# A two-layer transformer block on one core: opening's VectorE work in another order, last step and last rows re-staged

### What does this kernel compute?

```python
# layer 0
nx = ada_rmsnorm(x, cond, w_norm1, ...)
q, k, v = nx @ wq + bq, nx @ wk + bk, nx @ wv + bv
q, k = rope(q), rope(k)
probs = softmax(q k^T / sqrt(16))
x = x + (probs v) @ wo + bo
nx = ada_rmsnorm(x, cond, w_norm2, ...)
x = x + (gelu(nx @ w_gate) * (nx @ w_up)) @ w_down
# layer 1
h = sln(x, cond)                      # gamma * layernorm + beta
q, k, v = split(h @ Wqkv^T + bqkv)
att = softmax(q k^T) / sqrt(256)
h1 = (att v) @ Wp^T + bp + x
return sln(h1, cond) + h1
```

### Which lines change?

Opening: the maxima of jobs 0, 1 and 2 go ahead of other VectorE work (the second network's constants, the scaling of job 3, the low halves of q and k of job 3, the addition for job 0); the turn of job 3, its scaling on ScalarE and the projection of job 0 go one slot later; half of a weight subtraction goes three slots later; the load of the last weights is issued behind the stack of job 3. Last step: it gets a sequence of its own, in which the transposed scores are issued two slots ahead of the sums (`pv`), and job 62's projection is made in two halves around the last sum. Last rows: normalisation, turn, high and low halves, projection and addition of job 63 are done for 128 rows at a time, and the last shift is done by VectorE instead of GpSimd.

```diff
--- before.py
+++ after.py
@@ -227,6 +227,8 @@
 
         def bank_number(j, name):
 
+            if name == "out" and j == JOBS - 2:
+                return 2
             if name == "q1" and j < OPENED:
                 return 1
             if name == "V":
@@ -376,10 +378,44 @@
                                   probs[:, g % 2, k, h, :], start=k == 0, stop=k == TT - 1, skip_group_check=True)
                 last.then_inc(n.pv_made, 1)
 
+            def last_step():
+                j = JOBS - 1
+                scores_t(j, 0)
+                scores_t(j, 1)
+                pv(j - 1, 3)
+                max_turn(j, 1)
+                scores_t(j, 2)
+                scores_t(j, 3)
+                o_turn(j - 1)
+                pv(j, 0)
+                scores_t(j, 4)
+                scores_t(j, 5)
+                turn_attn(j - 1)
+                pv(j, 1)
+                scores_t(j, 6)
+                scores_t(j, 7)
+                pv(j, 2)
+                project_out_half(j - 1, 0)
+                pv(j, 3)
+                project_out_half(j - 1, 1)
+
+            def last_rows():
+
+                j = JOBS - 1
+                o_turn(j)
+                for tt in range(TT):
+                    wait(pe, n.o_normed, j, 1, tt + 1)
+                    for t in range(KT):
+                        last = turn(s_bank[tt][:, t * P:(t + 1) * P], attn[:, tt, t * P:(t + 1) * P])
+                    last.then_inc(n.a_turned, 1)
+                for tt in range(TT):
+                    wait(pe, n.a_low, j, 1, tt + 1)
+                    project_out_half(j, tt)
+
             def o_turn(j):
                 wait(pe, n.o_taken, j, 4, 4)
                 for tt in range(TT):
-                    o = take_bank(j, f"o{tt}", n.o_normed, j + 1)
+                    o = take_bank(j, f"o{tt}", n.o_normed, j + 1 + (tt if j == JOBS - 1 else 0))
                     for g in range(4):
                         last = turn(o[:, g * P:(g + 1) * P], oT[:, g, tt * P:(tt + 1) * P])
                     last.then_inc(n.o_turned, 1)
@@ -442,13 +478,25 @@
                 wait(pe, n.a_low, j, 1, 1)
                 if j == B:
                     pe.wait_ge(w1_low, 3)
-                o = take_bank(j, "out", n.res_added, j + 1)
                 for tt in range(TT):
-                    c = slice(tt * P, (tt + 1) * P)
-                    last = exact(o[:, tt * D:(tt + 1) * D], [((ath[:, k, c], atl[:, k, c]),
-                                                             (w(wh[0], k, 768, 1024), w(wl[0], k, 768, 1024)))
-                                                            for k in range(KT)])
-                last.then_inc(n.out_made, 1)
+                    project_out_half(j, tt)
+
+            def project_out_half(j, tt):
+                if j == JOBS - 2:
+                    wait(pe, n.a_low, j, 1, 1)
+                if j == JOBS - 1:
+                    o = t_bank[tt]
+                elif tt == 0:
+                    o = take_bank(j, "out", n.res_added, j + 1)
+                else:
+                    o = bank(j, "out")
+                at = 0 if j == JOBS - 1 else tt * D
+                c = slice(tt * P, (tt + 1) * P)
+                last = exact(o[:, at:at + D], [((ath[:, k, c], atl[:, k, c]),
+                                                         (w(wh[0], k, 768, 1024), w(wl[0], k, 768, 1024)))
+                                                        for k in range(KT)])
+                if tt == TT - 1 or j == JOBS - 1:
+                    last.then_inc(n.out_made, 1)
 
             def ffn_in(j, o, p, w_h, w_l, made):
                 for f in range(2):
@@ -556,6 +604,7 @@
                     weigh(1, sl)
                     if sl == 0:
                         max_turn(0, 1)
+                    if sl == 1:
                         turnA(3)
                     if sl == 3:
                         project_qk(3, 0)
@@ -576,6 +625,7 @@
                         turn_attn(0)
                     if sl == 4:
                         max_turn(2, 0)
+                    if sl == 5:
                         project_out(0)
                     if sl == 6:
                         turnA(4)
@@ -670,8 +720,10 @@
             third_step()
             for i in range(SHARED, SHORT):
                 long_step(i)
-            for i in range(SHORT, LAST_ITERATION + 1):
+            for i in range(SHORT, JOBS):
                 short_step(i)
+            last_step()
+            last_rows()
 
 
         @block.vector
@@ -851,6 +903,47 @@
                 for tt in range(TT):
                     V.tensor_scalar(x_ffn[:, tt, :], x_ffn[:, tt, :], rstd[1][:, tt:tt + 1], None, ALU.mult)\
                      .then_inc(n.scaled_row, 1)
+
+            def last_rows():
+                j = JOBS - 1
+                first = bank_number(j, "o0")
+                for tt in range(TT):
+                    o = d_banks[:, first + tt, :].rearrange("p (h c) -> p h c", c=32)
+                    wait(dve, n.o_turned, j, 2, tt + 1)
+                    V.reciprocal(rc[:, tt * H:(tt + 1) * H], o[:, :, HD]).then_inc(n.rc_made, 1)
+                    wait(dve, n.rc_made, j, 1, tt + 1)
+                    V.scalar_tensor_tensor(out=attn[:, tt, :].rearrange("p (h c) -> p h c", c=HD), in0=o[:, :, 0:HD],
+                                           scalar=D ** -0.5,
+                                           in1=rc[:, tt * H:(tt + 1) * H].unsqueeze(2).broadcast_to([P, H, HD]),
+                                           op0=ALU.mult, op1=ALU.mult).then_inc(n.o_normed, 1)
+                add_res(j - 1)
+                for tt in range(TT):
+                    part = slice(tt * P, (tt + 1) * P)
+                    wait(dve, n.a_high, j, 1, tt + 1)
+                    V.tensor_tensor(atl[:, :, part], s_bank[tt][:, 0:KT * P].rearrange("p (t n) -> p t n", t=KT), ath[:, :, part].bitcast(F32),
+                                    ALU.subtract).then_inc(n.a_low, 1)
+                sumsB(j - 1)
+                moments(j - 1, 1, n.msB, False)
+                gainB(j - 1)
+                wait(dve, n.res_loaded, j, 16, 16)
+                wait(dve, n.scaledB, j - MIDS, 2, 2)
+                wait(dve, n.shifted, j - MIDS - B, 1, 1)
+                for tt in range(TT):
+                    wait(dve, n.out_made, j, 1, tt + 1)
+                    V.tensor_tensor(mid_of(j)[:, tt, :], t_bank[tt][:, 0:D], x_res[:, tt, :],
+                                    ALU.add).then_inc(n.res_added, 1)
+                    if tt == 0:
+                        wait(dve, n.rstdB, j - 1, 1, 1)
+                    wait(dve, n.res_added, j, 1, tt + 1)
+                    V.bn_stats(st6[1][:, tt, :], mid_of(j)[:, tt, :]).then_inc(n.msB, 1)
+                moments(j, 1, n.msB, False)
+                gainB(j)
+                wait(dve, n.gs_loaded[j % 2], (j - B) // 2, 16, 16)
+                wait(dve, n.out_stored[j % 2], (j - B) // 2 - 1, 16, 16)
+                wait(dve, n.shifted, j - 1 - B, 1, 1)
+                V.tensor_tensor(out_of(j), mid_of(j), gs_of(j)[:, 1:2, :].broadcast_to([P, TT, D]), ALU.add).then_inc(n.shifted, 1)
+                for tt in range(TT):
+                    last_finish(tt)
 
             def last_finish(tt):
                 j = JOBS - 1
@@ -944,13 +1037,14 @@
                 for sl in range(SLOTS):
                     maxima(1, sl)
                     if sl == 0:
-                        low_half(1, 0)
+                        scaleA(3)
                     if sl == 1:
                         times_cos(2, 0)
                     if sl == 2:
                         norm_lowA(3)
                     if sl == 3:
                         qk_lower(2, 0)
+                        low_half(1, 0)
                     if sl == 4:
                         times_cos(2, 1)
                     if sl == 5:
@@ -965,21 +1059,20 @@
                         times_cos(3, 0)
                     if sl == 1:
                         norm_o(0)
-                    if sl == 2:
+                    if sl == 3:
                         qk_lower(3, 0)
-                    if sl == 3:
                         times_cos(3, 1)
                         attn_low(0)
                     if sl == 4:
                         sumsA(4)
                         moments(4, 0, n.msA, True)
+                    if sl == 5:
+                        qk_lower(3, 1)
                         dve.wait_ge(gs_stored, 16)
                         add_res(0)
-                    if sl == 5:
+                    if sl == 6:
                         sumsB(0)
-                        qk_lower(3, 1)
                         scaleA(4)
-                    if sl == 6:
                         moments(0, 1, n.msB, True)
                     if sl == 7:
                         scaleB(0)
@@ -1071,8 +1164,6 @@
                             hid_lower(i - 4, 3)
                         elif on(i + 1):
                             norm_lowA(i + 1)
-                        if i == JOBS:
```

(67 more changed lines are left out.)

### Where does the old version spend its time?

One profiled execution on the slowest core, in us unless ns is written; L12 is line 12 of the kernel. 1 busy time (PEld: TensorE's weight loads), 2 busy tenths in 40 slices (PEclk: granted clock), 3 DMA queues, 4 the chain that ended last, 5 costly groups with the idle time before them and its releaser, 6 DMA issues.

```text
span 1816.3 us, 45205 instructions
## 1 busy us (share of the span) xinstructions
PE 1768.9 (97%) x17232; PEld 1456.5 (80%) x17232; DVE 1392.3 (77%) x2529; ACT 1326.2 (73%) x2125; POOL 442.9 (24%) x387
## 2 busy tenths in 40 slices
PE   6799999999999999999999999999999999999996
PEld 6578888888888888888888888888777777777774
DVE  6787777777777777777777777666888888888886
ACT  3577777677767777777777677766878887878775
POOL 1313232323232323233332322100111111111112
PEclk9889999999999999999999999999999999999998
DMA  6522222222232223232222233222455555555452
GB/s 181 156 80 83 95 83 89 88 96 83 92 92 93 88 87 103 78 94 89 94 81 91 89 96 111 61 93 95 141 150 142 148 143 145 145 145 145 142 145 80
DMA packets 133591, 196.59 MB, mean 108 GB/s; under 512 B 21569, under 2 KB 57953, under 8 KB 132994
## 3 DMA queue, kind: packets, MB, share of 16 engines
q1 hardware_dynamic: 131858, 191.73, 35.4%
q10 hardware_dynamic: 1520, 1.97, 0.4%
HBM read 49.86 MB, written 25.23 MB: 41 GB/s over the span
## 4 chain that ended last, share of the span: by engine, by line
PE 94%; DVE 3%; issue 1%; DMA 1%; ACT 1%; POOL 0%; ACTq 0%; SPq 0%; POOLq 0%; DVEq 0%
PE d_banks L289 20%; PE d_banks L290 16%; PE d_banks L291 16%; PE o_bank L375 14%; PE s_pair L343 12%; PE d_banks L295 9%; PE t_pair L364 6%; DVE mx L740 1%; DMA x_in<-in_x 0%; ACT probs L1240 0%; DVE atl L865 0%; DVE qk_hl L891 0%; DVE qk_hl L900 0%; DMA stack<-qk_hl 0%; ACTq L1221 0%
## 5 line engine op out<-in xcount | busy, mean ns | idle before, releaser
L740 DVE TENSOR_REDUCE mx<-s_pair 128x4 f32<-128x1024 f32 x508 | 620.9, 1222 | 205.5 <-PE s_pair L343 201.4
L1240 ACT ACTIVATE probs<-t_pair 128x1024 f32<-128x1024 f32 x508 | 522.1, 1028 | 260.3 <-PE t_pair L364 254.1
L289 PE MATMUL d_banks<-nbh,wh 128*128 128x256 f32 x1024 | 299.0, 292 | 0.7 <-DVE qk_hl L900 0.7
L290 PE MATMUL d_banks<-nbh,wl 128*128 128x256 f32 x1024 | 288.0, 281 | 0.0
L291 PE MATMUL d_banks<-nbl,wh 128*128 128x256 f32 x1024 | 286.9, 280 | 0.0
L375 PE MATMUL o_bank<-probs,val 128*17 128x256 f32 x4096 | 274.0, 385 | 2.6 <-ACT probs L1240 2.6
L343 PE MATMUL s_pair<-stack 48*128 48x256 f32 x2032 | 257.8, 332 | 14.2 <-DVE mx L740 12.8
L343 PEld LDWEIGHTS s_pair<-stack 48*128 48x128 f32 x2032 | 152.8, 186 | 92.5 <-issue 34.8
L289 PEld LDWEIGHTS d_banks<-nbh,wh 128*128 128x128 f32 x1024 | 192.6, 188 | 32.8 <-issue 28.5
L364 PE MATMUL t_pair<-stack 49*128 49x256 f32 x2032 | 203.6, 278 | 0.7 <-ACT probs L1240 0.5
L290 PEld LDWEIGHTS d_banks<-nbh,wl 128*128 128x128 f32 x1024 | 192.7, 188 | 0.0
(11 more groups left out here) (142 smaller groups left out, 3758.0 us busy)
## 6 DMA issues: line engine op xcount, KB each, us to landing
stack<-qk_hl SPq DMA_DIRECT2D x753, 128.0 KB, 2.8
qk_sw<-qk SPq DMA_DIRECT2D x256, 64.0 KB, 2.0
x_in<-in_x SPq DMA_DIRECT2D x32, 256.0 KB, 3.2
x_res<-in_x SPq DMA_DIRECT2D x32, 256.0 KB, 2.6
mid<-x_rowed SPq DMA_DIRECT2D x32, 256.0 KB, 2.4
mid_n<-x_nrm SPq DMA_DIRECT2D x32, 256.0 KB, 3.3
x_in<-mid_n SPq DMA_DIRECT2D x32, 256.0 KB, 5.7
x_res<-mid SPq DMA_DIRECT2D x32, 256.0 KB, 5.1
```

The lines of the kernel that those rows point to most:

```text
L289: mm(o, ah, bh, start=start and k == 0, stop=False, skip_group_check=True)
L290: mm(o, al, bh, start=False, stop=False, skip_group_check=True)
L740: V.tensor_reduce(mx[:, half, :, s::HALF].rearrange("p q c -> p c q"), pair[:, :, :].rearrange("p c (q k) -> p c q k", q=TT), AX_X, ALU.ma ...
L1240: A(probs[:, g % 2, :, h:h + 2, :].rearrange("p k j q -> p j k q"), pair[:, :, :].rearrange("p c (k q) -> p c k q", k=TT), ACT.Exp, scale= ...
```

### How long did it take before?

| | |
|---|---|
| median of 3 runs | 1821.05 us (1820.72 to 1821.67) |
| profiled execution | 1818.08 us |
| its span in the trace | 1816.3 us |
| PE busy | 1768.9 us, 97% |
| DVE busy | 1392.3 us, 77% |
| ACT busy | 1326.2 us, 73% |
| POOL busy | 442.9 us, 24% |
| mean granted TensorE clock | 0.988 |

### What was expected?

TensorE is busy 9 tenths or more in steady state, so removing its idle time in the opening and the last step with its rows should move the whole span: 5.5 + 1.7 + 1.5 = 8.7 us, so 1812.4 us, range 1808.0 to 1817.0.

### What happened to the run time?

The edit saved 0.55% of the run time.

| | before | after |
|---|---|---|
| median | 1821.05 us (five executions, 1819.67 to 1822.19) | 1810.98 us (five, 1810.45 to 1811.62) |
| ratio, 95% interval | | 0.9945 [0.993, 0.996] |
| profiled execution | 1818.08 us | 1810.98 us |
| its span | 1816.3 us | 1809.2 us |
| PE busy | 1768.9 us | 1768.7 us |

The kernel is 10.1 us (0.55%) faster; TensorE makes the same matmuls and is busy for the same time, so what has gone is time in which it stood idle. The two traced spans differ by 7.1 us: the traced execution of before was one of its quicker ones, and single executions of this kernel scatter by some microseconds. Where the spans differ is read from the same five points of the program in each trace.

A forecast was written before the change was run, and what follows sets the result against it.

The forecast's parts named there:

- The opening, counted at 5.5 us: Opening: putting a maximum ahead of each of three VectorE stalls, with the moved work still to be done, gains 5.5 us.
- VectorE's stalls ahead of three maxima: Opening: VectorE stands still, then does work the maximum does not need, three times while scores wait; 9.2 us in all.
- a share for work that must still be done: Opening: moved work still falls between later maxima and one turn waits behind it; no separate size given.
- The last step, counted at 1.7 us: Last step: transposed scores issued two ahead shrink the exponentials' stalls of 1.70 and 1.26 us; net gain 1.7 us.
- the price: Last step: the maxima's rows leave later and the normalisation stands ahead of a copy; taken off within the 1.7 us.
- The last rows, counted at 1.5 us: Last rows: full-width steps overlap in halves and the shift leaves GpSimd, against job 62's additions in between; gain 1.5 us.
- the overlap: Last rows: the chain of full-width steps, with 0.69 us for the subtraction, overlaps in halves; part of the 1.5 us.
- The work on job 62 between the halves: Last rows: VectorE does job 62's additions in between, counted against the gain; no separate size given.
- The ways to the slow side: Opening: moved subtractions delay job 3's stack of q and k, or its weights come late behind it; slower, chance 0.03.
- The figure given for the slow side: Whole kernel: 1823 us, if the opening loses 5 us more than the end gains; chance of slower 0.03.

### Why was the prediction right, and which of its terms were not?

The time was forecast at 1812.4 us, in 1808.0 to 1817.0 us, faster by over 0.2%; it came to 1811.0 us, 10.1 us and 0.55% faster than before. Two things made it so, neither of which touches the long middle of the kernel, where both traces run in step. The one is the opening's new order, 4 to 5 us: with the opening alone changed the kernel took 1815.8 us against 1820.8 us, and with it put back under the new end 1814.9 us against 1811.0 us. The other is the end, 4.1 us in the traces: with the end alone changed the kernel took 1814.9 us, 5.9 us less than the kernel before. The last step takes 10.22 us instead of 13.11 us in every trace with its new order, and the last rows 14.6 us instead of 15.8 us in every trace with the halves.

**The opening, counted at 5.5 us, gave 4 to 5 us.** The count took VectorE's stalls ahead of three maxima and the work behind them (9.2 us) and took off a share for work that must still be done; no row gives the 5.5 us itself, and that it came close is in part luck. The stalls did go, and two steps carry the gain: that of job 1, where the scaling of job 3 moved behind a maximum, and that of job 2, where the low halves of q and k of job 3 and the addition for job 0 did. With both put back, and all else as changed, the kernel took 1815.1 us, the time with the whole opening put back. But their worth doesn't follow the size of their stalls. The stalls of job 2's step are 6.8 us of the 9.2 us; with that step alone put back the kernel took 1811.0 us, no more than with the whole change, though VectorE's stalls of 1.68 us and 1.17 us were there again. With job 1's step alone put back it took 1813.1 us. Whether either order takes out part of what the other does is not shown: singly they cost 2.1 and 0.1 us, together 4.2 us, and five executions of a kernel scatter by 3 to 4 us.

**What the count left out: the clock.** The matmuls of the opening run at either of two levels. A sum of 16 matmuls takes 1.91 us at the lower and 1.06 us at the upper, so a stretch at the lower level costs about as much as one of the stalls. Between the first two maxima of job 3 its cost stands alone, since TensorE is never idle there and does the same 41 matmuls in every kernel: 3.34 us at a granted clock of 1.00 in the kernel before, 4.75 us at 0.69 in the kernel after, 5.32 us at 0.60 with job 2's step put back. That is all of the loss of lead, from 4.5 to 3.1 us, that the kernel after shows there. It isn't the new order's doing: with the old opening under the new end the same stretch took 4.86 us, at 0.65.

How much of the opening runs at the lower level differs between executions of the same code. Three traces have the new opening whole: the mean granted clock from 54 to 120 us is 0.84 in one and 0.79 in two, and the second maximum of job 3 starts at 106.44 us in the one and at 107.7 us in the two. Two traces have the old opening whole: 0.82 in the kernel before, and 0.84 under the new end, where that maximum starts at 109.57 and 106.54 us. Single executions of the kernel before say the same for the whole program. Of 38 beside the experiments the ten whose mean clock was 0.985 or less took 1820.8 to 1823.5 us, and the five at 0.989 or more 1817.3 to 1819.1 us; the traced one had 0.988. So a pair of traces can show 3.0 us for an opening that is worth 4 to 5 us by medians. The Trainium skill, page "TensorE: Matmul & The Clock Gate", section "What's actually happening", says that a gate lets through half or all of the pulses according to how busy the array has lately been; the two durations of the same group, 1.91 and 1.06 us, agree with two levels. That the new orders gain partly by keeping the clock up is not shown: the traces of the new opening have 0.79 and 0.84, those of the old 0.82 and 0.84, and no run here changes TensorE's idle time without changing the order.

**The last step, counted at 1.7 us, gave 2.9 us.** The mechanism was right: with the transposed scores two ahead of the sums, the exponentials wait 0.93 and 0.30 us where they waited 1.70 and 1.26 us. TensorE's idle time in the step falls from 2.65 to 0.39 us, and 0.6 us of its work, the second half of job 62's projection, moves behind the last sum, where TensorE had waited. Mis-sized was the price: the forecast held that the later copy of the row maxima and the normalisation ahead of a copy would take back 1.2 us more. They cost next to nothing. The late row landed at 1789.46 us, as TensorE finished the sum before the scores that need it, and the wait of 0.93 us that is left stands behind turns and a sum on TensorE.

**The last rows, counted at 1.5 us, gave 1.2 us, by another way in part.** With the rows done whole behind the same last step it is 16.7 us from the start of the last sum to the end, with halves and VectorE's shift 14.6 us; at most 0.55 us of the difference is the first kernel's own order. The forecast saw the overlap: the last projection starts 4.8 us behind the start of the last sum instead of 6.1 us in the kernel before, and TensorE waits 0.49 us for the first low half instead of 1.50 us. It did not see what the clock adds: the projection's twelve matmuls follow each other at 0.12 us, at a granted clock of 1.00, where they followed at 0.21 us, at 0.53, so they take 1.0 us less. Nor did it see who then ends the kernel. The two halves of the projection were ready at about 1800.3 and 1801.05 us, but VectorE, busy with job 62's moments and norm, added them at 1801.72 and 1802.58 us. Those 1.0 us were lost again: from the end of the projection to the end of the span it is 8.2 us, where it was 7.0 us. An estimate from the old pace (the sixth matmul ends 1.4 us and the twelfth 2.7 us behind the start) has the halves ready at 1800.8 and 1802.1 us, still ahead of VectorE. The work on job 62 between the halves, which the forecast named as a price, is what bounds this part now, by this trace.

**The ways to the slow side did not come.** The pieces of job 3's stack left 2.0 us sooner than before (85.59 against 87.59 us). The last weights were asked for 6.0 us later (90.72 against 84.76 us); with their load put back in front the kernel took 1811.6 us, which is no measurable difference. Nor did the place of the second network's constants matter (1811.0 us with the old one). The figure given for the slow side doesn't fit its words: if the opening lost 5 us more than the end gains, the time would be 1826 us; 1823 us is a loss of 5 us in the opening against the 3.2 us counted for the end.

What stays open: how the opening's 4 to 5 us divide into idle time and clock, whether its two steps overlap in what they gain, why whole last rows cost 4.3 us by the medians and 2.1 us in the trace, and the 1 us between the sum of the parts (4.1 and 5.0) and the 10.1 us measured, which is within the intervals.

### What carries over to other kernels?

When several stalls lie in one pipeline that fills, don't price a cure by the length of its stall: here stalls of 6.8 us, put back alone, cost nothing that could be measured. Undo the cures singly and together, and with enough executions to tell the sum from the parts. When a chain is shortened, look at which engine ends it next: a projection that ran 1.0 us faster gained nothing, since VectorE was busy with another job's norm. And for gains of a few microseconds in a start-up at a changing clock, trust medians: one traced execution of the old order was as quick as the new.

### What did the runs show of the hardware?

The same 41 matmuls, done without a gap, took 3.34 us at a granted clock of 1.00, 4.75 us at 0.69 and 5.32 us at 0.60. Executions of the same opening code differ in which stretches TensorE runs at its lower level: with the new opening the second maximum of job 3 started at 106.44 us in one trace and at 107.7 us in two. Behind the same wait of 1.50 us the last projection ran at 0.21 us per matmul nearly from its start in one trace, and in another at 0.12 us for its first half. VectorE's subtractions of 128x256 took 0.42 us each, or up to 1.5 us: the pair took 2.58 us in the kernel before, 1.99 us after, and 0.76 us with the old opening under the new end. In the first two traces GpSimd ran operations of 128x512 beside them (87.17 to 89.84 us in the kernel before, 85.17 to 87.87 us after); in the third it was idle until 86.00 us, when the pair, begun at 85.47 us, was at its end. No run changed GpSimd's part alone, so that this is the cause is not shown.
